# Two-block transformer on eight cores: block 1's split read from a shifted slice instead of a DMA copy, a longer list of zero matmuls, and new turn tables

**Profile.** The page is one execution under the profiler, slowest core; times in us unless marked ns, Lnnn a source line. Parts: engine busy times, 40 slices in busy tenths (PEclk is TensorE's granted clock), DMA queues, the critical chain, the costliest instruction groups (busy, mean ns, idle before and its releaser), DMA issues.

```text
span 376.7 us, 8484 instructions; the slowest of 8 cores (372.7 to 376.7 us)
## 1 busy us (share of the span) xinstructions
PE 333.3 (88%) x2971; PEld 245.5 (65%) x2971; DVE 268.3 (71%) x664; ACT 234.5 (62%) x627; POOL 206.9 (55%) x238
## 2 busy tenths in 40 slices
PE   6899988998999979887966999999986889999995
PEld 3456656675876646554744677788874556788894
DVE  5354845655786566889999889645699999954365
ACT  2102544555768678898586497796454568887752
POOL 4227542552445525446858688835267898783420
PEclk9569999999999999999699699999999999999999
DMA  5634202011000910001001140310100131011001
GB/s 106 153 84 97 74 22 72 9 43 45 3 1 22 269 32 1 2 14 65 6 17 42 62 137 3 81 44 2 39 19 12 49 91 50 3 44 44 3 2 56
DMA packets 17105, 18.03 MB, mean 48 GB/s; under 512 B 3886, under 2 KB 13736, under 8 KB 17064
## 3 DMA queue, kind: packets, MB, share of 16 engines
q1 hardware_dynamic: 16824, 17.30, 16.7%
q10 hardware_dynamic: 240, 0.20, 0.3%
HBM read 7.46 MB, written 0.52 MB: 21 GB/s over the span
## 4 chain that ended last, share of the span: by engine, by line
PE 48%; DVE 23%; SPq 9%; issue 8%; ACT 7%; DMA 3%; POOL 2%; DVEq 0%; ACTq 0%; POOLq 0%
SPq L262 7%; PE bank L1935 4%; PE bank L2001 4%; PE bank L1950 3%; PE bank L1911 3%; PE bank L1894 3%; PE bank L1813 3%; DVE l_ra L2116 3%; DVE l_ss L2125 3%; DVE l_rb L2120 2%; PE bank L126 2%; PE bank L2012 2%; DVE l_qkT L2149 2%; PE bank L1864 2%; PE bank L180 2%
## 5 line engine op out<-in xcount | busy, mean ns | idle before, releaser
L765 POOL TENSOR_SCALAR_AFFINE_SELECT a_probs<-a_probs 128x512 f32<-128x512 f32 x48 | 29.7, 634 | 36.5 <-ACT a_probs L853 36.2
L2373 ACT ACTIVATE l_probs<-bank,l_negm 128x128 f32<-128x128 f32 x128 | 45.2, 384 | 3.0 <-DVE l_negm L2157 2.8
L2263 POOL TENSOR_TENSOR l_qk<-l_ra,l_rb 128x512 f32<-128x512 f32 x32 | 40.8, 1285 | 7.3 <-DVE l_rb L2120 7.2
L682 DVE TENSOR_REDUCE a_negm<-bank 128x2 fp32r<-128x512 f32 (+1 forms) x48 | 32.0, 687 | 17.9 <-PE bank L432 13.0
L2278 POOL TENSOR_TENSOR l_probs<-l_probs,l_rec 128x512 f32<-128x512 f32 x32 | 32.9, 1040 | 16.0 <-DVE l_rec L2164 16.0
L2271 POOL TENSOR_TENSOR l_qk<-l_qk,l_rn 128x512 f32<-128x512 f32 x32 | 33.5, 1063 | 5.9 <-DVE l_rn L2141 5.7
L1813 PE MATMUL bank<-l_wsplit,l_hsplit 128*128 128x512 f32 x96 | 31.7, 445 | 2.4 <-DVE l_rb L2120 1.5
L120 ACT ACT_TABLE_LOAD x25 | 32.1, 1283 | 1.2 <-PEq L2542 0.8
L853 ACT ACTIVATE a_probs<-bank 128x512 f32<-128x512 f32 x48 | 27.0, 591 | 8.7 <-PE bank L476 8.4
L2373 ACT ACTIVATION_READ_ACCUMULATOR l_probs<-bank,l_negm 128x1 f32 x128 | 28.7, 224 | 0.0
L1864 PE MATMUL bank<-ident,l_qk 128*128 128x128 f32 x128 | 21.2, 290 | 8.2 <-DVE l_qkT L2149 5.6
(11 more groups left out here) (261 smaller groups left out, 898.1 us busy)
## 6 DMA issues: line engine op xcount, KB each, us to landing
l_hv<-l_hsplit SPq DMA_DIRECT2D x8, 256.0 KB, 2.5
l_ve<-l_v SPq DMA_DIRECT2D x8, 256.0 KB, 3.2
a_k_dense<-a_qk_halves SPq DMA_DIRECT2D x12, 128.0 KB
l_wqkv<-in_wqkv SPq DMA_DIRECT2D x2, 768.0 KB, 5.9
a_q_apart<-a_qk_halves SPq DMA_DIRECT2D x42, 32.0 KB
l_hs<-l_h SPq DMA_DIRECT2D x8, 128.0 KB, 2.0
l_ve<-l_v SPq DMA_DIRECT2D x8, 128.0 KB, 3.4
l_w<-in_w SPq DMA_DIRECT2D x2, 341.0 KB, 5.3
```

Source lines behind the costliest of these rows:

```text
L682: nc.vector.tensor_reduce(negm[:, p, h:h + n, 0 if k == 0 else 1], sbank[at % 2][:, :].rearrange("p (h k) -> p h k", h=n), axis=AX_X, op=A ...
L2263: nc.gpsimd.tensor_tensor(qk[:, p, c, :, :], ra[:, c % 2, :, :], rb[:, c % 2, :, :], ALU.add).then_inc(s_sum, 1)
L2373: last = nc.scalar.activation(probs[:, c, k, :], sbank[c % 2][:, k * P:(k + 1) * P], ACT.Exp, bias=negm[:, p, c, k:k + 1], accum_out=rsum[ ...
```

**Timings so far.**

| what | value |
|---|---|
| time, median of 3 | 378.01 us (376.07 to 378.47) |
| span of the profiled execution (core 7) | 376.7 us |
| spans of the 8 cores | 372.7 to 376.7 us |
| mean granted TensorE clock, dies 0 and 1 | 0.964, 0.963 |
| TensorE busy | 333.3 us (88%) |
| VectorE busy | 268.3 us (71%) |
| ScalarE busy | 234.5 us (62%) |
| GpSimd busy | 206.9 us (55%) |
| chain that ended last: PE, DVE, SP's queue, issue | 48%, 23%, 9%, 8% |

**Reference program.**

```python
x = x + ga * _L0_attn_ref(modulated(layernorm(x)))      # block 0
x = x + gb * _L0_ffn_ref(modulated(layernorm(x)))
x = x + ga * _L1_attn_ref(modulated(layernorm(x)))      # block 1, recurrence
h = _layernorm(x) * (1 + cb) + sb
x = x + gb * _L1_ffn_ref(h)                             # block 1, two layers

def _layer(x, wqkv, ...):
    h = shift_token(x)       # second half of the features comes from one token earlier
    qkv = h @ wqkv
    ...
    x = x + o @ wo
    h = shift_token(x)
    ...
    return x
```

**Modification.**

- The DMA stages shift and shift_again and the tiles `hs` and `hv` are gone. The split reads `h[:, i % B, 0:S]` and waits for what the DMA waited for; the v projection reads `hsplit`, and the split of unit i waits for the v projection of unit i-2.
- stay_warm has 111 places instead of 73. Up to the first projection of block 0 (proj_q of unit 0) there are 23 of them instead of 16; from place 280 of TensorE's list on there are 41 instead of 18.
- The tables of turns of all five engines are new, the order of the first loads among them.

```diff
-    hs = sb("hs", [P, 2, S])
     hsplit = sb("hsplit", [P, 2, SPLIT - 1, S], F32R)
-    hv = sb("hv", [P, 2, SPLIT - 1, S], F32R)
...
-        def shift(i, p):
-            if i == 0:
-                since(sp, const_set, 0)
-            if i < B:
-                since(sp, s_hT, i)
-            else:
-                since(sp, s_ff, i - B)
-            since(sp, s_split, i - 2, 2)
-            sp.dma_start(hs[:, p, :], h[:, i % B, 0:S]).then_inc(s_hs[p], 16)
-
-        def shift_again(i, p):
-            since(sp, s_split, i, 2)
-            since(sp, s_v, i - 2, T)
-            sp.dma_start(hv[:, p, :, :].bitcast(F32), hsplit[:, p, :, :].bitcast(F32)).then_inc(s_hv[p], 16)
...
         def proj_v(t):
             def stage(i, p):
                 since(pe, s_wlo, i // B)
+                since(pe, s_split, i, 2)
                 if t == 0:
...
-                    moved(pe, s_hv, i, p)
...
-                product(ybank, hv, p, t, 2).then_inc(s_v, 1)
+                product(ybank, hsplit, p, t, 2).then_inc(s_v, 1)
...
         def split(i, p):
-            moved(pool, s_hs, i, p)
-            moved(pool, s_hv, i - 2, p)
+            if i == 0:
+                since(pool, const_set, 0)
+            if i < B:
+                since(pool, s_hT, i)
+            else:
+                since(pool, s_ff, i - B)
             since(pool, s_proj, i - 2, CH)
-            nc.gpsimd.tensor_tensor(hsplit[:, p, 0, :], hs[:, p, :], one[:, :].to_broadcast([P, S]),
+            since(pool, s_v, i - 2, T)
+            shifted = h[:, i % B, 0:S]
+            nc.gpsimd.tensor_tensor(hsplit[:, p, 0, :], shifted, one[:, :].to_broadcast([P, S]),
                                     ALU.mult).then_inc(s_split, 1)
             since(pool, s_split, i, 2, 1)
-            nc.gpsimd.tensor_tensor(hsplit[:, p, 1, :], hs[:, p, :], hsplit[:, p, 0, :].bitcast(F32),
+            nc.gpsimd.tensor_tensor(hsplit[:, p, 1, :], shifted, hsplit[:, p, 0, :].bitcast(F32),
                                     ALU.subtract).then_inc(s_split, 1)
```

From TensorE's tables, block 0 and the first rows of block 1's layers:

```diff
-            (first_modulations, 0, (15,)),
-            (xT, 0, (13, 30, 46, 107,)),
-            (proj_q, 0, (18, 31, 59, 112,)),
+            (first_modulations, 0, (21,)),
+            (xT, 0, (23, 35, 66, 126,)),
+            (proj_q, 0, (25, 36, 69, 129,)),
...
-            (stay_warm, 0, (0, 1, 2, 3, 4, 5, 6, 7, 8, 9, 10, 11, 12, 14, 16, 17, 19, 21, 23, 24, 25, 26, 27, 28, 29, 33, 34, 35, 36, 38, 39, 40, 43, 44, 45, 47, 48, 51, 54, 60, 76, 78, 83, 88, 135, 151, 154, 216, 226, 256, 260, 261, 266, 268, 276, 283, 289, 291, 292, 293, 294, 296, 299, 301, 305, 310, 313, 315, 316, 317, 318, 319, 320,)),
+            (stay_warm, 0, (0, 1, 2, 3, 4, 5, 6, 7, 8, 9, 10, 11, 12, 13, 14, 15, 16, 17, 18, 19, 20, 22, 24, 26, 27, 30, 31, 32, 33, 34, 37, 38, 39, 40, 41, 42, 43, 44, 46, 47, 48, 49, 50, 51, 54, 58, 59, 62, 81, 82, 86, 91, 92, 94, 95, 110, 113, 114, 118, 130, 131, 169, 170, 179, 183, 186, 187, 224, 240, 242, 281, 282, 284, 285, 286, 289, 290, 293, 297, 298, 302, 303, 304, 305, 306, 311, 316, 321, 322, 326, 327, 328, 329, 336, 341, 343, 344, 345, 346, 347, 349, 350, 352, 353, 354, 355, 357, 358, 359, 360, 361,)),
...
-            (xT, 0, (304, 323, 339, 355,)),
-            (proj(0), 0, (321, 331, 345, 364, 431, 442, 454, 465,)),
+            (xT, 0, (334, 356, 378, 397,)),
+            (proj(0), 0, (351, 368, 386, 403, 468, 478, 491, 504,)),
```

More of the change, by code:

```diff
@@ L323, in sync @@
         return (
[L324 to L335, removed]
+            (load(0), 0, (2,)),
+            (load(1), 0, (3,)),
+            (load(2), 0, (0,)),
+            (load(3), 0, (4,)),
+            (load(4), 0, (10,)),
+            (load(5), 0, (12,)),
+            (load(6), 0, (1,)),
+            (load(7), 0, (7,)),
+            (load(8), 0, (6,)),
+            (load(9), 0, (15,)),
+            (load(10), 0, (11,)),
+            (load(11), 0, (16,)),
             (stack, 0, (17, 21, 25, 31,)),
@@ new lines, in tensor @@
+            (xT, 0, (23, 35, 66, 126,)),
+            (proj_q, 0, (25, 36, 69, 129,)),
+            (out_bias, 0, (53,)),
+            (proj_k, 0, (28, 52, 83, 134,)),
+            (proj_v, 0, (29, 55, 89, 158,)),
+            (scores(0), 0, (56, 96, 135, 192,)),
+            (scores(1), 0, (57, 98, 139, 194,)),
+            (scores(2), 0, (60, 101, 142, 198,)),
+            (scores(3), 0, (61, 102, 144, 199,)),
+            (scores(4), 0, (63, 105, 150, 204,)),
+            (neg_t(0), 0, (64, 106, 152, 201,)),
@@ new lines, in tensor @@
+            (scores(5), 0, (65, 111, 153, 205,)),
+            (neg_t(1), 0, (68, 119, 160, 215,)),
+            (scores(6), 0, (67, 112, 156, 208,)),
+            (scores(7), 0, (70, 117, 159, 210,)),
+            (scores_t(0), 0, (72, 116, 161, 216,)),
+            (scores(8), 0, (71, 122, 164, 221,)),
+            (scores_t(1), 0, (73, 120, 162, 217,)),
+            (scores(9), 0, (74, 124, 167, 227,)),
+            (scores_t(2), 0, (78, 121, 165, 225,)),
+            (scores_t(3), 0, (79, 137, 172, 230,)),
@@ new lines, in tensor @@
+            (neg_t(2), 0, (75, 132, 175, 232,)),
+            (scores(10), 0, (76, 125, 180, 231,)),
+            (scores_t(4), 0, (85, 138, 174, 233,)),
+            (scores(11), 0, (77, 128, 184, 236,)),
+            (scores_t(5), 0, (88, 141, 176, 244,)),
+            (values(0), 0, (84, 133, 178, 235,)),
+            (scores_t(6), 0, (99, 143, 195, 245,)),
+            (back(0), 0, (87, 136, 181, 238,)),
+            (values(1), 0, (93, 146, 191, 252,)),
+            (neg_t(3), 0, (90, 140, 188, 248,)),
@@ new lines, in tensor @@
+            (scores_t(7), 0, (100, 145, 197, 249,)),
+            (back(1), 0, (97, 149, 196, 255,)),
+            (scores_t(8), 0, (103, 147, 200, 250,)),
+            (values(2), 0, (109, 155, 207, 261,)),
+            (scores_t(9), 0, (104, 148, 202, 256,)),
+            (scores_t(10), 0, (107, 151, 211, 258,)),
+            (back(2), 0, (115, 157, 212, 263,)),
+            (scores_t(11), 0, (108, 154, 213, 260,)),
+            (values(3), 0, (123, 163, 219, 266,)),
+            (back(3), 0, (127, 171, 222, 268,)),
@@ L734, in vector @@
[L734 to L739, removed]
+            (measure, 0, (1, 5, 9, 10,)),
+            (normalise, 0, (3, 8, 11, 44,)),
+            (out_bias, 0, (14,)),
+            (rotate(0), 0, (6, 12, 27, 50,)),
+            (rotate(1), 0, (7, 13, 28, 51,)),
+            (masks, 0, (16,)),
@@ new lines, in vector @@
+            (maxima(0), 0, (17, 33, 53, 74,)),
+            (maxima(1), 0, (18, 35, 54, 76,)),
+            (maxima(2), 0, (19, 36, 55, 78,)),
+            (maxima(3), 0, (20, 37, 56, 80,)),
+            (maxima(4), 0, (21, 39, 58, 82,)),
+            (maxima(5), 0, (22, 40, 59, 83,)),
+            (maxima(6), 0, (23, 41, 61, 87,)),
+            (maxima(7), 0, (24, 43, 62, 88,)),
+            (maxima(8), 0, (25, 45, 63, 93,)),
+            (maxima(9), 0, (26, 46, 67, 97,)),
+            (maxima(10), 0, (29, 47, 69, 98,)),
@@ L740, in vector @@
+            (maxima(11), 0, (31, 48, 70, 101,)),
+            (divide(0), 0, (30, 52, 71, 106,)),
+            (divide(1), 0, (32, 57, 77, 112,)),
+            (divide(2), 0, (42, 60, 89, 117,)),
+            (divide(3), 0, (49, 64, 94, 119,)),
+            (modulations, 0, (15,)),
+            (gated_bias, 0, (38,)),
+            (add, 0, (65, 84, 104, 124,)),
+            (stats, 0, (66, 85, 105, 125,)),
         )
@@ L781, in gpsimd @@
         return (
[L782 to L798, removed]
+            (clear, 0, (0, 7,)),
+            (inverse_root, 0, (1, 2, 5, 22,)),
+            (add_terms, 0, (3, 6, 15, 30,)),
+            (low_half, 0, (4, 8, 16, 35,)),
+            (blocked(0), 0, (9, 24, 38, 55,)),
+            (blocked(1), 0, (10, 25, 39, 56,)),
+            (blocked(2), 0, (11, 26, 40, 58,)),
+            (blocked(3), 0, (12, 27, 42, 59,)),
+            (blocked(4), 0, (13, 28, 43, 60,)),
+            (blocked(5), 0, (14, 29, 44, 64,)),
+            (blocked(6), 0, (17, 31, 46, 66,)),
+            (blocked(7), 0, (18, 32, 48, 67,)),
+            (blocked(8), 0, (19, 33, 49, 69,)),
+            (blocked(9), 0, (20, 34, 50, 70,)),
+            (blocked(10), 0, (21, 36, 51, 71,)),
+            (blocked(11), 0, (23, 37, 53, 72,)),
+            (deviation, 0, (41, 52, 63, 77,)),
         )
@@ L907, in scalar @@
[L907 to L915, removed]
+            (high_half, 0, (4, 10, 23, 51,)),
+            (copy_neg(0), 0, (9, 28, 50, 80,)),
@@ new lines, in scalar @@
+            (copy_neg(1), 0, (12, 33, 55, 86,)),
+            (exps(0), 0, (13, 32, 56, 87,)),
+            (exps(1), 0, (14, 34, 57, 88,)),
+            (exps(2), 0, (15, 35, 62, 94,)),
+            (exps(3), 0, (18, 41, 63, 95,)),
+            (copy_neg(2), 0, (16, 39, 64, 96,)),
+            (exps(4), 0, (19, 42, 69, 98,)),
+            (exps(5), 0, (20, 43, 70, 102,)),
+            (copy_pv(0), 0, (17, 40, 66, 99,)),
+            (exps(6), 0, (24, 45, 75, 103,)),
```

(151 more changed lines are left out.)

299 lines of the change are left out of this document (63 added, 236 removed).

**After the run.** The edit cost 2.3% of the run time.

The changed kernel took 385.68 us (median of five runs) against 376.86 us for the kernel before on the same chips: a ratio of 1.0231, 95% interval 1.0198 to 1.0264. It is slower, where 372.8 us was forecast. The spans of the eight cores are 381.2 to 383.9 us (before: 372.7 to 376.7 us).

A forecast was written before the change was run, and what follows sets the result against it. The prediction took TensorE's in-order list and clock as what counts, busy 88% of the span. Its terms, -3 -1 -3 +0.8 +1 = -5.2 us, gave 372.8 us, range 366 to 379 us.

The forecast's parts named there:

- The clock at the start holds: Before the first transposes, extra zeros fill 1.92 us of TensorE idle time, so the clock holds at 9.4 to 28.3 us: -3 us.
- The dip to 0.64 at 179 to 188 us shrinks: Extra zeros in the middle lessen the clock dip at 179 to 188.4 us; VectorE is busy there, so only 1 us gained.
- The copies' landing time: Copies to the split's input take 2.0 us each to land, idling GpSimd 8.0 us in five units; removal gains 3 us.
- the second copy: The copy for the v projection also leaves, but that projection stands far enough behind it: no gain.
- the further zeros: 38 more zero matmuls, 14.4 us of TensorE: 0.8 us lost ahead of the first projection, 1 us on the path elsewhere.
- The strongest way to the other side: 23 further zeros behind place 280 delay ready work, costing 8.7 us; with the 5.2 us gain only half realised, 384 us.

**Why the prediction was wrong.**

The main cause of the measured outcome is the new order of turns, with the zeros listed in it, ahead of block 1's first projection: the kernel reached that projection at 178.1 us instead of 169.1 us (median of the cores), while the new data path with the old turns, the old zeros and four buffers took 377.2 us against 377.4 us, a ratio of 0.9994. With the changed kernel edited at four places (three turns of GpSimd and VectorE moved, and the last 23 zeros left out) the ratio came down from 1.023 to 1.003 (0.999 to 1.007). Two of the moved turns were collisions between VectorE and GpSimd. Of the single shares one is separated, and by the cores' spans only: with GpSimd's memset alone moved ahead the average core was 3.6 us faster.

The step that failed is the one that the prediction did not take: it summed clock, copies and zeros, forecast 5.2 us less, and let the new tables count for nothing, with no reason given. They cost more than all its gains: the time rose by 8.8 us. Point by point:

- "The clock at the start holds, worth 3 us." The clock held: 1.00 from 9.4 to 28.3 us, where the kernel before had 0.50 and 0.65, and the first projection of block 0 began at 9.4 us instead of 10.2 us. The 3 us did not arrive, since the first scores began at 31.5 us instead of 30.1 us. VectorE's modulations, tensor_scalar operations on 4 to 16 elements a partition, now stand in front of the masks, and GpSimd's memset of 3.51 us held them (3.4 to 4.6 us each, side by side, 4.6 us together). TensorE waited 5.47 us, and the clock fell to 0.64 from 28.3 to 37.7 us. With the memset alone moved ahead TensorE waited 2.28 us, the first scores began at 28.2 us, and the clock of that stretch was 0.82: 1.9 us of gain was there at the first scores and had been given back. The SBUF page of the Trainium skill ("SBUF — State Buffer", section "Who interferes with whom") says that a VectorE instruction in a two-port mode, which a tensor_scalar can enter under conditions on its operands, and a GpSimd operation exclude one another for a whole instruction, and that a tensor_reduce does not take part. The trace agrees: the tensor_scalars lasted 3.4 to 4.6 us, and in the kernel before the same memset (33.33 to 36.84 us) ran beside six reductions (31.95 to 36.22 us) that took 4.27 us in all and were not held (their inputs lay in PSUM, so the trace does not tell the operation from the place of its input).
- "The dip to 0.64 at 179 to 188 us shrinks, worth 1 us." At that place it went (0.64 before, 1.00 after, medians of the cores), and others came: the mean clock of the dies is 0.961 and 0.966 after, 0.964 and 0.963 before. No gain.
- "The copies' landing time is worth 3 us of 8.0 us of GpSimd's idle time." It was worth nothing: with the copies gone and the old turns and zeros kept the ratio was 0.9994 (0.9975 to 1.0013). The idle time was real, but it was not on the path: in the kernel before, the chain of waits holds neither of the copies nor the split on any of the eight cores. Input to projection took 5.9 us with and without the copies: without them the split fell on VectorE's split of block 1's weights and took 2.13 us instead of 0.81 us. And the projection itself had 2 us to spare in both kernels: its first three products ended 2.0 us before VectorE, busy with its own list, came to their result (median of the cores). That the second copy is worth nothing was forecast, and the run agrees, since both copies together were worth nothing.
- "Of the further zeros 1.8 us lie on the path." About right for those that were tested, and not the main cause. In the changed kernel seven zeros, 2.6 us, lie on the chain of waits directly ahead of block 1's first projection; with the last 23 left out, from block 1's first input to that projection took 1.3 us less, and by time the ratio was 1.0172 instead of 1.0231, with intervals that overlap. The other 15 further zeros were not tested. Another 18 in the middle, as many as the kernel before has there, were left out on top of the four edits: the ratio was 1.0080 instead of 1.0029, with a mean granted clock of 0.958 instead of 0.968.
- "The strongest way to the other side: the 23 zeros stand in front of ready work, 384 us." The time was near by luck, the reason wrong in the main: 8.7 us were counted for these zeros, and some 1.3 us were found for them ahead of the first projection. The larger part lies with the turns, those of VectorE and GpSimd among them, which no row of the prediction looked at.

What the new tables were good for shows behind the projection: block 1's layers took 200.0 us instead of 202.1 us, and 198.1 to 200.2 us in the traces of all kernels with the new turns, against 201.8 us with the old turns and the new data path.

What stays open: the stretch from the first scores of block 0 to the end of the experts takes 120.8 us in the changed kernel and 116.8 us before, and still 118.6 us with the four edits, none of which aims at it; a clock of 0.90 instead of 1.00 from 31 to 60 us (medians of the cores) may be a part of it. Open too are what the two moved turns of VectorE are worth alone (the weight split later, and the rotation tables earlier, which shows no effect in its trace), what two buffers instead of four cost, and the new start order of the loads.

**What to carry to other kernels.**

When a change comes with a new order for in-order engines, the order is a change of its own and wants its own price: look for each short VectorE operation that comes to lie beside a long GpSimd one, and the other way round, and ask what stands behind it. An idle wait in the profile is worth its length only if something on the longest path waits for the work behind it, and if the work that comes free does not run into the next holder: removing a 2 us copy here put the split beside a 1.86 us operation, in front of a reader that was 2 us late anyway, and nothing came out. Before filler matmuls are blamed for a slower kernel, take them out and look at the clock. And when single executions are compared, look first at an event that the edit cannot have touched: here such events differed by 1 to 3 us.

**What the runs showed of the hardware.**

- A VectorE tensor_scalar of 128 x 16 elements took 3.42 us while a GpSimd memset of 3.51 us ran, 0.16 us otherwise, on all eight cores. One of 128 x 4 elements took 4.61 us: it began beside a GpSimd tensor_tensor of 1.27 us, and the memset that followed held it on. Six reductions out of PSUM beside the same memset took 4.27 us in all, 0.71 us each; two of them after it took 1.28 us.
- It goes both ways: a GpSimd tensor_tensor of 128 x 256 took 2.12 us beside a VectorE tensor_tensor of 2.06 us with both inputs in SBUF, 0.61 us alone. The same section of the Trainium skill states this for a VectorE instruction with two SBUF inputs against a GpSimd instruction that reads SBUF; the trace agrees. In these cases the length of a held operation is about its own plus the rest of the holder's.
- Without 18 idle-filling matmuls of 0.38 us in the middle the granted clock from 140 to 160 us was 0.87 instead of 0.97 (medians of the cores; 0.66 instead of 0.98 on core 7, where 77 matmuls took 19.04 us of busy time and 97 had taken 16.76 us), and the mean over eight executions 0.958 instead of 0.968. The time went the same way, a ratio of 1.0080 instead of 1.0029, with intervals that touch.
